# Vision-transformer layer with a mixture of experts: the MLP's last product as three fp32r passes

**Trace summary.** One profiled execution on the slowest core, in us unless ns is written; L12 is line 12 of the kernel. 1 busy time (PEld: TensorE's weight loads), 2 busy tenths in 40 slices (PEclk: granted clock), 3 DMA queues, 4 the chain that ended last, 5 costly groups with the idle time before them and its releaser, 6 DMA issues.

```text
span 666.4 us, 16183 instructions
## 1 busy us (share of the span) xinstructions
PE 632.7 (95%) x6168; PEld 566.7 (85%) x6168; DVE 529.2 (79%) x1136; ACT 368.1 (55%) x676; POOL 228.1 (34%) x431
## 2 busy tenths in 40 slices
PE   5699999999999998888999999999999999999987
PEld 4678888888888886678999999999999999999975
DVE  5468888888888888625998888888888888888783
ACT  2244545454545455426876666776666766776640
POOL 1165665666666665800222222111222222101110
PEclk9689999999999999798999999999999999999999
DMA  9491131313131201001344433333444433222330
GB/s 261 141 364 62 49 100 48 96 48 96 48 96 48 96 7 47 8 14 45 72 88 88 88 69 72 65 68 77 88 88 88 88 80 64 59 61 59 77 71 13
DMA packets 25682, 53.28 MB, mean 80 GB/s; under 512 B 3782, under 2 KB 14320, under 8 KB 24928
## 3 DMA queue, kind: packets, MB, share of 16 engines
q1 hardware_dynamic: 19744, 33.56, 15.8%
q0 software_dynamic: 5184, 18.88, 15.3%
q10 hardware_dynamic: 704, 0.19, 0.2%
HBM read 28.87 MB, written 4.85 MB: 51 GB/s over the span
## 4 chain that ended last, share of the span: by engine, by line
PE 53%; DVE 1%; ACT 1%; issue 0%; DVEq 0%
PE ps_o L1427 10%; PE ps_o L1405 10%; PE ps_s L216 5%; PE ps_s L215 5%; PE ps_s L214 5%; PE ps_s L1418 5%; PE ps_yl L214 3%; PE ps_yl L215 3%; PE ps_yl L216 3%; PE ps_x L257 1%; PE ps_x L258 1%; PE ps_x L259 1%; PE ps_x L246 1%; DVE wT L1271 0%; ACT silu L1340 0%; ACT L1340 0%
## 5 line engine op out<-in xcount | busy, mean ns | idle before, releaser
L1179 POOL DMA_DIRECT2D coef<-pair x36 | 31.8, 882 | 266.5 <-DVE pair L1240 226.7
L603 POOL TENSOR_TENSOR diag<-nident,mx 112x448 bf16<-112x448 f32 x88 | 85.1, 989 | 31.4 <-DVE mx L697 31.4
L1366 ACT ACTIVATE epair<-pair,neg_lse 128x1024 f32<-128x1024 f32 x76 | 81.2, 1140 | 19.0 <-DVE neg_lse L1219 19.0
L1227 DVE TENSOR_TENSOR pair<-sims 128x1024 f32<-128x1024 f32 x76 | 90.8, 1218 | 0.0
L1427 PE MATMUL ps_o<-up,wT 128*128 128x256 f32 x304 | 70.6, 387 | 3.9 <-DVE wT L1271 3.9
L1427 PEld LDWEIGHTS ps_o<-up,wT 128*128 128x128 f32 x304 | 58.8, 194 | 13.1 <-DVE wT L1271 4.3
L1405 PE MATMUL ps_o<-wd,hid 128*128 128x256 f32 x304 | 68.9, 380 | 0.7 <-DVE res L1280 0.7
L862 ACT ACTIVATE kT<-ps_x,bk 128x112 f32<-128x112 f32 x44 | 13.2, 350 | 100.3 <-PE ps_x L1005 100.3
L1405 PEld LDWEIGHTS ps_o<-wd,hid 128*128 128x128 f32 x304 | 56.4, 190 | 7.8 <-issue 1.0
L1329 ACT ACTIVATE gate<-ps_s,bg 128x256 f32<-128x256 f32 (+1 forms) x80 | 30.5, 468 | 58.8 <-PE ps_s L216 58.8
L214 PE MATMUL ps_yl<-hfT_hi,down_lo 128*128 128x256 f32 (+1 forms) x160 | 48.9, 305 | 5.4 <-ACT silu L1340 5.4
(11 more groups left out here) (145 smaller groups left out, 1766.2 us busy)
## 6 DMA issues: line engine op xcount, KB each, us to landing
coef<-pair POOLq DMA_DIRECT2D x36, 512.0 KB, 4.7
xT<-in_xT SPq DMA_DIRECT2D x22, 336.0 KB, 4.5
xin<-in_x SPq DMA_DIRECT2D x22, 336.0 KB, 4.6
hx<-h_dram SPq DMA_DIRECT2D x19, 128.0 KB, 4.3
hr<-h_dram SPq DMA_DIRECT2D x19, 128.0 KB, 3.1
h_dram<-h SPq DMA_DIRECT2D x21, 111.0 KB
out<-res SPq DMA_DIRECT2D x18, 128.0 KB, 4.4
down<-in_down SPq DMA_DIRECT2D x1, 1024.0 KB, 6.0
```

The costliest lines, as they stand in the source:

```text
L603: pool.tensor_tensor(diag[0:C, heads, :], nident[:, :].unsqueeze(1).to_broadcast([C, HB, C]), mx[:, heads].unsqueeze(2).to_broadcast([C, H ...
L1227: dve.tensor_tensor(pair[:, n, :, :], sims[:, t % 2, 0, n, 0:XR].unsqueeze(2).to_broadcast([128, XR, NK]), sims[:, t % 2, 1, n, :].unsquee ...
L1366: act.activation(epair[:, n, :, :], pair[:, n, :, :], ACT.Exp, bias=neg_lse[:, n:n + 1]).then_inc(q["epair_ready"], 1)
```

**Starting point.**

| | before |
|---|---|
| time, median of 3 runs | 668.43 us (668.36 to 670.83) |
| profiled execution, its own time | 668.14 us |
| its span | 666.4 us |
| TensorE matmul busy | 632.7 us (95%) |
| VectorE busy | 529.2 us (79%) |
| ScalarE busy | 368.1 us (55%) |
| GpSimd busy | 228.1 us (34%) |
| MLP's last product (L1405), busy | 68.9 us |
| experts' last product (L1427), busy | 70.6 us |

**Reference program.**

```python
q = (hidden_states @ Wq).reshape(b, t, 2, H, RET // 2)
sim = jnp.einsum('btphn,hkpn->pbthk', q, keys)
sc, ix = jax.lax.top_k(sim, KPH)
...
scores, pk = jax.lax.top_k(all_sc, KPH)
idx = jnp.take_along_axis(all_ix, pk, axis=-1)
de = down_embed[idx]
ue = up_embed[idx]
w = jnp.einsum('btd,bthkd->bthk', hidden_states, de)
w = jax.nn.silu(w) * jax.nn.softmax(scores, axis=-1)
experts_states = jnp.einsum('bthk,bthkd->btd', w, ue)
mlp = jax.nn.silu(hidden_states @ Wg + bg) * (hidden_states @ Wu + bu) @ Wd + bd
return mlp + experts_states
```

**Modification.**

`hid` is replaced by `hid_hi` and `hid_lo`, and `wd` by `wd_hi` and `wd_lo`. VectorE multiplies `upp` into `gate` in place; ScalarE copies this to `hid_hi`, rounding it to fp32r (`round_hid`); VectorE subtracts `hid_hi` from it into `hid_lo` (`split_hid`); and TensorE does three fp32r passes where it did one in fp32 (`mlp_out`). `wd` is split once, at the end of the first stage. To make room, `up` and `bd` are loaded at the start of the second stage, `upp` has one buffer, `hxb` and `res` are gone (the residual is kept and updated in `hr`), and the next residual is loaded only when the result in that buffer has been stored.

```diff
-        wd = sb("wd", [128, KF, D])
+        wd_hi = sb("wd_hi", [128, KF, D], F32R)
+        wd_lo = sb("wd_lo", [128, KF, D], F32R)
...
+                    if has(-1) and not has(0):
+                        low_wide(3, wd_lo, wd, wd_hi)
...
+                    if has(0) and not has(1):
+                        round_wide(wd_hi, wd)
...
                 def load_residual(t):
                     if t >= 2:
-                        sp.wait_ge(q["hxb_ready"], t - 1)
+                        sp.wait_ge(stored[t % 2], 16 * (t // 2))
...
+                sp.dma_start(bd[:, :], I["bd"].to_broadcast([128, D])).then_inc(w_b3, 16)
+                sp.dma_start(up[:, :, :], I["up"]).then_inc(w_b3, 16)
...
                 for t in range(-2, NB + 1):
                     if 4 <= t + 6 < NB:
                         load_h(t + 6)
+                    if t >= 1:
+                        store(t - 1)
                     if 0 <= t + 1 < NB:
                         load_residual(t + 1)
-                    if t >= 1:
-                        store(t - 1)
...
-                    pool.tensor_tensor(hxb[:, t % 2, :], hr[:, t % 2, :], bd[:, :], ALU.add).then_inc(q["hxb_ready"], 1)
+                    pool.tensor_tensor(hr[:, t % 2, :], hr[:, t % 2, :], bd[:, :], ALU.add).then_inc(q["hxb_ready"], 1)
...
                 def mlp(c):
+                    w = width(c // 2)
+                    dve.wait_ge(q["gate_ready"], c + 1)
+                    dve.wait_ge(q["up_ready"], c + 1)
+                    dve.tensor_tensor(gate[:, :, 0:w], gate[:, :, 0:w], upp[:, :, 0:w],
+                                      ALU.mult).then_inc(q["mlp_ready"], 1)
+
+                def split_hid(c):
                     p, half = c // 2, c % 2
                     w = width(p)
-                    dve.wait_ge(q["gate_ready"], c + 1)
-                    dve.wait_ge(q["up_ready"], c + 1)
-                    if p >= 2:
-                        dve.wait_ge(q["out_ps"], 2 * p - 2)
-                    dve.tensor_tensor(hid[:, p % 2, half * HM:(half + 1) * HM, 0:w], gate[:, :, 0:w],
-                                      upp[:, c % 2, :, 0:w], ALU.mult).then_inc(q["hid_ready"], 1)
+                    dve.wait_ge(q["hid_hi_ready"], c + 1)
+                    dve.tensor_tensor(hid_lo[:, p % 2, half * HM:(half + 1) * HM, 0:w], gate[:, :, 0:w],
+                                      hid_hi[:, p % 2, half * HM:(half + 1) * HM, 0:w],
+                                      ALU.subtract).then_inc(q["hid_ready"], 1)
...
                     if t >= 1:
                         weights(t - 1)
+                    if c - 1 < 2 * NP:
+                        split_hid(c - 1)
                     if now:
                         pick(t, 0)
                         pick(t, 1)
...
+                def round_hid(c):
+
+                    p, half = c // 2, c % 2
+                    w = width(p)
+                    act.wait_ge(q["mlp_ready"], c + 1)
+                    if p >= 2:
+                        act.wait_ge(q["out_ps"], 2 * p - 2)
+                    act.activation(hid_hi[:, p % 2, half * HM:(half + 1) * HM, 0:w], gate[:, :, 0:w],
+                                   ACT.Copy).then_inc(q["hid_hi_ready"], 1)
...
                         exp_best(t)
+                    if c - 1 < 2 * NP:
+                        round_hid(c - 1)
+                    if now:
                         log_sums(t)
...
                     for m in range(KF):
-                        pe.matmul(ps_out[:, 0:D], hid[:, p % 2, m, cols], wd[:, m, :], start=m == 0, stop=False)
+                        hi, lo = hid_hi[:, p % 2, m, cols], hid_lo[:, p % 2, m, cols]
+                        pe.matmul(ps_out[:, 0:D], hi, wd_lo[:, m, :], start=m == 0, stop=False)
+                        pe.matmul(ps_out[:, 0:D], hi, wd_hi[:, m, :], start=False, stop=False)
+                        pe.matmul(ps_out[:, 0:D], lo, wd_hi[:, m, :], start=False, stop=False)
```

More of the change, by code:

```diff
@@ L98, in vit_tower @@
         minus_one = sb("minus_one", [128, 1])
-        wd = sb("wd", [128, KF, D])
+        wd_hi = sb("wd_hi", [128, KF, D], F32R)
+        wd_lo = sb("wd_lo", [128, KF, D], F32R)
         bg = sb("bg", [128, KF])
         bu = sb("bu", [128, KF])
-        bd = sb("bd", [128, D])
         simw_hi = sb("simw_hi", [128, KD, 2 * PH * NK], F32R)
         simw_lo = sb("simw_lo", [128, KD, 2 * PH * NK], F32R)
-        up = sb("up", [128, NE // 128, D])
         h1 = sb("h1", [C, 2, D])
@@ L113, in vit_tower @@
         w_b2 = sem("w_b2")
+        w_b3 = sem("w_b3")
         const_f = sem("const_f")
@@ L167, in vit_tower @@
             keys = sp_("keys", [RET, 2 * PH, NK])
+            ln1_b_rep = sp_("ln1_b_rep", [128, KP, C])
+            share = sp_("share", [128, 128])
         down_hi = sb("down_hi", [128, KD, NE], F32R)
@@ L192, in vit_tower @@
                    "up_ready silu_ready top_ready grid_ready best_ready rel_ready negm_ready erel_ready z_ready "
-                   "log_ready lse_ready pair_ready epair_ready picked_ready hid_ready sum_ready rest_ready "
+                   "log_ready lse_ready pair_ready epair_ready picked_ready mlp_ready hid_hi_ready hid_ready sum_ready rest_ready "
                    "low_done high_done last_ready coefT_ps wT_ready out_ps res_ready const_ready").split()
@@ L358, in vit_tower @@
             lin_lo = sa("lin_lo", [128, KP, D], F32R)
-            ln1_b_rep = sa("ln1_b_rep", [128, KP, C])
-            share = sa("share", [128, 128])
             lin_bias = sa("lin_bias", [C, D])
@@ L377, in vit_tower @@
             wg = sa("wg", [128, KD, F])
+            wd = sa("wd", [128, KF, D])
             xin = sa("xin", [C, 2, PD])
@@ L473, in vit_tower @@
                 (wg[:, :, :], I["wg"]), (wu[:, :, :], I["wu"]), (bg[:, :], I["bg"]), (bu[:, :], I["bu"]),
-                (wd[:, :, :], I["wd"]), (up[:, :, :], I["up"]), (bd[:, :], I["bd"].to_broadcast([128, D])),
+                (wd[:, :, :], I["wd"]),
             ]
@@ L1110, in sbb @@
                 return cb.enter_context(nc.sbuf_tensor(name, shape, dt))
+            up = sbb("up", [128, NE // 128, D])
+            bd = sbb("bd", [128, D])
             hr = sbb("hr", [128, 2, D])
-            hxb = sbb("hxb", [128, 2, D])
             gate = sbb("gate", [128, HM, PW])
-            upp = sbb("upp", [128, 2, HM, PW])
-            hid = sbb("hid", [128, 2, KF, PW])
+            upp = sbb("upp", [128, HM, PW])
+            hid_hi = sbb("hid_hi", [128, 2, KF, PW], F32R)
+            hid_lo = sbb("hid_lo", [128, 2, KF, PW], F32R)
             silu2 = sbb("silu2", [128, 2, KF, PW])
@@ L1127, in vit_tower @@
             wT = sbb("wT", [128, NE // 128, 128])
-            res = sbb("res", [128, 2, D])
             stored = [cb.enter_context(nc.semaphore(f"stored{u}")) for u in (0, 1)]
@@ L1153, in store @@
                     sp.dma_start(out[rows_at(t) + 128 - new:rows_at(t) + 128, :],
-                                 res[128 - new:128, t % 2, :]).then_inc(stored[t % 2], 16)
+                                 hr[128 - new:128, t % 2, :]).then_inc(stored[t % 2], 16)
+                sp.dma_start(bd[:, :], I["bd"].to_broadcast([128, D])).then_inc(w_b3, 16)
+                sp.dma_start(up[:, :, :], I["up"]).then_inc(w_b3, 16)
                 for u in (0, 1):
@@ L1170, in _ @@
                 pool.memset(heads_one[:, :], float(PH)).then_inc(q["const_ready"], 1)
+                pool.wait_ge(w_b3, 32)
                 def add_heads(t, half, done):
@@ L1183, in residual_base @@
                     pool.wait_ge(hr_loaded[t % 2], 16 * (t // 2 + 1))
-                    if t >= 2:
-                        pool.wait_ge(q["res_ready"], t - 1)
-                    pool.tensor_tensor(hxb[:, t % 2, :], hr[:, t % 2, :], bd[:, :], ALU.add).then_inc(q["hxb_ready"], 1)
+                    pool.tensor_tensor(hr[:, t % 2, :], hr[:, t % 2, :], bd[:, :], ALU.add).then_inc(q["hxb_ready"], 1)
                 for t in range(-1, NB):
@@ L1277, in result @@
                     dve.wait_ge(q["out_ps"], t + 1)
-                    if t >= 2:
-                        dve.wait_ge(stored[t % 2], 16 * (t // 2))
-                    dve.tensor_tensor(res[:, t % 2, :], ps_out[:, 0:D], hxb[:, t % 2, :],
+                    dve.tensor_tensor(hr[:, t % 2, :], ps_out[:, 0:D], hr[:, t % 2, :],
                                       ALU.add).then_inc(q["res_ready"], 1)
@@ L1345, in ups @@
                     act.wait_ge(q["up_ps"], c + 1)
-                    if c >= 2:
-                        act.wait_ge(q["hid_ready"], c - 1)
+                    if c:
+                        act.wait_ge(q["mlp_ready"], c)
                     for i in range(HM):
                         m = c % 2 * HM + i
-                        last = act.activation(upp[:, c % 2, i, 0:w], ps_u[:, i // 2, (i % 2) * PW:(i % 2) * PW + w],
+                        last = act.activation(upp[:, i, 0:w], ps_u[:, i // 2, (i % 2) * PW:(i % 2) * PW + w],
```

(2 more changed lines are left out.)

**Outcome.** Change in run time: -1.2%.

| | before | after |
|---|---|---|
| time, median of 5 runs each | 668.43 us (667.40 to 670.83) | 660.96 us (659.84 to 663.62) |
| ratio | | 0.9876, 95% interval 0.9848 to 0.9904 |
| profiled execution, its own time | 668.14 us | 662.02 us |
| its span | 666.4 us | 660.2 us |
| TensorE matmul busy | 632.7 us | 624.2 us |

The change makes the kernel 1.2% faster, 7.5 us by the medians.

The account below looks back on a forecast made before the run. The prediction took TensorE to bound the second stage. From 668.4 us it took off 12.0 for the shorter block over 19 tiles and added 2.5 for exposed subtractions: 658.9, given as 659 us, range 655.5 to 665.

Parts of the forecast that it names:

- The block's gain: MLP's product to model width on TensorE: 24 fp32r passes at 0.113 us, 2.72 us against 3.35, 0.63 us less a tile.
- The number of tiles: Second stage: the 0.63 us saved per tile was counted over 19 tiles, 12.0 us.
- The loss at start and end: Second stage's start and end: copy, subtraction and weight load not hidden there, put at two exposed subtractions, 2.5 us.
- VectorE has room: Second-stage tiles: VectorE gives up 1.86 of 2.67 us idle, so TensorE stays the limit with about 0.8 us to spare.
- The way to a slower kernel that was named: Each tile: VectorE's waits can't be given up, 1.23 us shows against 0.63 saved, 680 us; chance of slower 0.07.

**Why the prediction was right, and where its terms were off.**

The kernel got faster because TensorE's block for the MLP's last product got shorter, 2.91 us in place of 3.35, in a stage where TensorE sets the time. The prediction said so, gave 659 us (655.5 to 665), and 660.96 us was measured, a ratio of 0.9876 (0.9848 to 0.9904). With this product put back to plain fp32 and all else of the change kept, the kernel took 671.20 us, 1.0024 (1.0000 to 1.0048) of before, and 14 of its steady tiles took 260.27 us, as before the change; after it they took 252.52.

**The block's gain, mis-sized.** Forecast were 24 passes at the up product's pace of 0.113 us, 2.72 us in place of 3.35, so 0.63 us a tile. The block takes 2.91 and gives 0.44: its passes start 0.119 us apart, which makes 2.85, and the next block can't start before 2.91 in any case (below). That the pace read from one block of one product holds for another product was the step that failed. Even the up product does not keep it: in the kernel before its blocks take 2.74 us in one tile and 2.83 in the next, and the one that was read was of the short kind. Weight loads of the kernel before, the up product one tile earlier:

```profile
480.40 0.19 PEld L214 LDWEIGHTS ps_s<-hfT_hi,wu_lo 128*128 128x128 f32 x1
...
483.22 0.19 PEld L257 LDWEIGHTS ps_x<-simw_lo,hfT_hi 128*128 128x128 f32 x1
```

The first stage has a nearer relative, a product whose activations stand in the array and whose weights move through it, and its passes start 0.117 us apart (160.03 to 161.67 us, 14 steps). No run shows that the roles of the operands are the reason. Sending the passes to two halves of the PSUM bank left the pace at 0.118 (one execution, in which half of the features did not reach the result).

**A gain that was not forecast.** Behind the block comes the product with the experts' down embedding, in fp32r. Behind plain fp32 matmuls its first step takes 0.21 us, behind fp32r passes 0.11. The change takes this 0.1 us away. Together a tile gets 0.44 + 0.11 = 0.55 us shorter: 18.59 to 18.04.

**The number of tiles, over-counted.** The saving was multiplied by all 19 tiles, 12.0 us. It shows in full in 15, for 8.3 us. From the 16th wT to the end the kernel with the plain fp32 product took 56.23 us and the kernel after 55.61, so the shorter block gave 0.6 us there and 9.0 us in all. In these last tiles TensorE waits for VectorE, 4.5 us in the kernel before and 5.7 after, and a shorter block gives little. One small loss there belongs to the shared buffers, by the traces alone: the residual, now loaded only after a store, reaches GpSimd late, and its addition falls on VectorE's chain. GpSimd after, 634 to 640 us:

```profile
636.38 1.58 POOL L1193 TENSOR_TENSOR hr<-hr,bd 128x256 f32<-128x256 f32 x1 [5.50 <-DMA hr<-h_dram]
```

and VectorE meanwhile:

```profile
637.31 0.68 DVE L1231 TENSOR_TENSOR neg_lse<-neg_m,log_z 128x4 f32<-128x4 f32 x1
```

This operation took 0.16 us at the same place before, and ends with GpSimd's addition here (637.99 and 637.97 us). That is 0.5 us of the 0.78 by which the kernel with the plain product is slower than the kernel before from the 16th wT on. Without the subtraction the operation took 0.68 there too, so the subtraction is not what stretches it.

**The loss at start and end, near its size, but not where it was put.** Forecast were 2.5 us, two exposed subtractions, at the start and at the end of the stage. The rest of the change costs 1.6 us in all by the kernel with the plain product, with an interval from 0 to 3.2, so that 2.5 is not shown to be wrong. In the profiled executions the two places where it shows are 0.37 us at the start and 0.78 in the last tiles, of which 0.5 is the stretched operation. Leaving the subtraction out took 0.5 to 0.7 us off the start (31.85 us against 32.31 to 32.51 in the three kernels that have it and ran there at the same clock) and nothing off the end (55.79 against 55.61). The profiled execution of the kernel after also lost about 1.4 us at the stage's start to a granted clock of 0.66 in its first 5 us; three other kernels with the same early load ran there at 1.00, so the load alone doesn't bring it, and no run ties it to the change.

The sum came within 2 us partly by luck: the gain was set about 3 us too high (12.0 against 9.0), and the loss, by its middle value, about 1 us too high.

**VectorE has room: right.** The prediction left VectorE about 0.8 us a tile to spare after the subtraction; from 370 to 590 us it was idle for about 1.0 us a tile. Leaving the subtraction out did not shorten the tile (18.04), and the kernel took 659.14 us, 0.9850 (0.9812 to 0.9888). The way to a slower kernel that was named, the subtraction showing in full in each tile, did not come: the waits it needed could be given up.

**What the prediction did not see.** Another engine was close behind. With a third of the block's passes left out as well, the tile stayed at 18.04 us (662.55 us, 0.9909, 0.9883 to 0.9934), though TensorE had about 0.95 us less to do. Between TensorE's gate product and its down product lies a chain on ScalarE: four gate activations, which need the gate product, and behind them a silu that needs nothing from them, but that must have read `ps_yl` before the down product overwrites it. In the kernel after, TensorE's weight loads and ScalarE:

```profile
488.69 0.19 PEld L1431 LDWEIGHTS ps_o<-wd_lo,hid_hi 128*128 128x128 f32 x1
...
491.42 0.19 PEld L1433 LDWEIGHTS ps_o<-wd_hi,hid_lo 128*128 128x128 f32 x1
491.60 0.19 PEld L216 LDWEIGHTS ps_yl<-hfT_hi,down_lo 128*128 128x128 f32 x1
```

```profile
489.00 1.57 ACT L1341 ACTIVATE gate<-ps_s,bg 128x256 f32<-128x256 f32 x4 [2.14 <-PE ps_s L218]
490.44 1.04 ACT L1352 ACTIVATE silu<-ps_yl 128x1024 f32<-128x1024 f32 x1
```

Silu ends at 491.48, and the down product loads its weights at 491.60. From the first weight load behind the gate product (488.69) that is 2.91 us, and it is 2.91 us with 16 passes in between as with 24. The fp32 block of 3.35 us covered it; the three passes, 2.85 us, fall 0.06 short of it. At the forecast 2.72 us the block would have gained no more than at 2.85. With silu moved ahead of the gate activations, and two passes, the tile fell to 17.31 us and the kernel to 648.73 us (0.9672, 0.9632 to 0.9712). Three passes with silu first were not run; from the 0.06 us of waiting in a tile the estimate is a gain of that size and no more.

The Trainium skill, Perfetto Trace Analysis, section Identifying the Most-Contended Engine, says to optimize the engine with the highest occupancy first, and to judge TensorE not by the busy time of its matmuls but by that of its weight loads and by its share of the peak rate. In the tiles of the kernel after, TensorE's weight loads are busy for 96%, VectorE for 94% and ScalarE for 75%. Taking work from TensorE alone (two passes) or from VectorE alone (no subtraction) did not shorten them; it took another order on ScalarE before the lighter block on TensorE showed.

**What to carry to other kernels.**

Price a matmul block by the first weight load of the block behind it, and read the pace in several tiles and from more than one product: here one product's blocks alternated between 2.74 and 2.83 us. Look at the step behind the block too. Multiply by the tiles in which that engine is the limit, not by all. Before an engine's block is made shorter, follow what else must happen between the block before and the block behind on other engines: that chain is the floor, and a piece that needs nothing from the rest of it can be moved out of it.

**What the runs showed of the hardware.**

- Plain fp32 against three fp32r passes, 128x128 by 128x256, 8 products: 3.35 us against 2.85 for the passes themselves, 15% less. The Trainium skill, FP8 and Floating Point Precision, section TensorE Precision Notes, counts four passes for a true FP32 product. By that count, which no trace here shows, 24 passes stand against 32 and the fp32 block has an estimated 0.105 us for each, against 0.119 for an fp32r pass: a quarter fewer passes save less than a quarter of the time.
- fp32r passes of one shape, 128x128 by 128x256, start 0.1135 to 0.1225 us apart at a granted clock of 1.00, each figure the average of a block of 24. The Trainium skill, TensorE: Matmul & The Clock Gate, section "Wait — 56ns, not 53.3ns?", gives columns / 2.4 GHz + 2.5 ns; for 256 columns that makes an estimate of 109 ns. No block here of 24 fp32r passes that load weights for every pass got there.
- A change from plain fp32 to fp32r costs TensorE about 0.1 us at the first pass: the down product's first step takes 0.21 us behind the fp32 block and 0.11 behind the fp32r passes.
- A small operation on VectorE can be held until an addition on GpSimd ends. In the kernel after, VectorE's 128x32 `rel` took 0.73 us in place of 0.18 in six tiles, each time when it started 0.04 us behind GpSimd's 128x256 addition of the residual and ended 0.05 behind it, and the 128x4 `neg_lse` of the last tiles took 0.68 in place of 0.16. Of these two operations none from 330 us on was as long without such an overlap, in any of the eight traces. GpSimd at one of the six places, where VectorE's `rel` runs from 507.04 to 507.77:

```profile
507.00 0.73 POOL L1193 TENSOR_TENSOR hr<-hr,bd 128x256 f32<-128x256 f32 x1
```

- A TensorE without a wait in its records can still be held: the wait of 0.06 us ahead of the down product shows only as a step of 0.18 us between weight loads instead of 0.12. With silu moved ahead of the gate activations, and two passes, this step is 0.12.
